# Attention with distance bins and a mixture-of-experts feed-forward: the first group's bins first, roots by logarithm and exponential, and tile 0's scores ahead of the later projections

**Profile.** One profiled execution on the slowest core, in us unless ns is written; L12 is line 12 of the kernel. 1 busy time (PEld: TensorE's weight loads), 2 busy tenths in 40 slices (PEclk: granted clock), 3 DMA queues, 4 the chain that ended last, 5 costly groups with the idle time before them and its releaser, 6 DMA issues.

```text
span 205.4 us, 6455 instructions
## 1 busy us (share of the span) xinstructions
PE 178.9 (87%) x2584; PEld 137.9 (67%) x2584; DVE 156.9 (76%) x413; ACT 109.2 (53%) x216; POOL 65.0 (32%) x120
## 2 busy tenths in 40 slices
PE   3778957899789999999999999899999779799981
PEld 2456626477676777876877866486777269699971
DVE  6589997699995796779677773798789793569466
ACT  3376883453444437444744378976860173988400
POOL 7452999100000020002000200423886867404300
PEclk9999996999999999999999999999999997999997
DMA  5993699316996468899810001010000002300007
GB/s 132 270 228 105 133 342 402 105 26 221 293 285 198 167 214 115 285 350 390 292 28 0 3 0 35 19 53 5 0 0 0 3 12 50 45 3 0 3 0 208
DMA packets 30437, 25.78 MB, mean 126 GB/s; under 512 B 8884, under 2 KB 24519, under 8 KB 30408
## 3 DMA queue, kind: packets, MB, share of 16 engines
q1 hardware_dynamic: 27032, 23.53, 38.5%
q10 hardware_dynamic: 3120, 1.31, 2.3%
q0 software_dynamic: 256, 0.52, 1.7%
HBM read 17.76 MB, written 2.36 MB: 98 GB/s over the span
## 4 chain that ended last, share of the span: by engine, by line
PE 48%; DVE 30%; ACT 7%; issue 7%; POOL 2%; DMA 2%; SPq 1%; DVEq 1%; ACTq 0%
PE pair L1219 8%; PE pair L1233 5%; PE pair L1258 5%; PE pair L1351 4%; PE pair L1246 4%; PE pair L1303 4%; DVE mx L884 4%; PE pair L1474 3%; PE pair L1490 3%; PE pair L1503 3%; DVE PR L887 2%; DVE G L1024 2%; ACT PR L661 2%; DVE early L780 2%; DMA b_rows<-in_L_xattn_bv_dram 2%
## 5 line engine op out<-in xcount | busy, mean ns | idle before, releaser
L409 POOL TENSOR_TENSOR rstd<-vare,half_neg 128x4 f32<-128x4 f32 x8 | 9.6, 1194 | 98.6 <-DVE vare L836 90.1
L661 ACT ACTIVATE PR<-PR 128x1024 f32<-128x1024 f32 x16 | 16.9, 1056 | 25.0 <-DVE PR L887 25.0
L1219 PE MATMUL pair<-BD,OH 128*128 128x64 bf16 x768 | 26.3, 196 | 1.9 <-DVE OH L802 1.8
L1219 PEld LDWEIGHTS pair<-BD,OH 128*128 128x128 bf16 x768 | 25.6, 100 | 3.4 <-DVE BD L876 2.6
L668 ACT ACTIVATE PT<-pair 128x512 f32<-128x512 f32 x32 | 17.4, 595 | 18.1 <-PE pair L1246 18.0
L884 DVE TENSOR_REDUCE mx<-pair 128x16 f32<-128x1024 f32 x16 | 19.4, 1211 | 3.0 <-PE pair L1233 2.9
L1233 PE MATMUL pair<-KD,QT 64*64 64x256 f32 x256 | 21.2, 404 | 0.1
L1258 PEld LDWEIGHTS pair<-VD,PT 128*64 128x64 f32 x512 | 16.4, 138 | 6.8 <-issue 6.8
L1246 PE MATMUL pair<-ident,PR 128*128 128x128 f32 x128 | 17.0, 276 | 3.6 <-ACT PR L661 3.3
L887 DVE TENSOR_TENSOR PR<-pair,mx 128x1024 f32<-128x1024 f32 x16 | 19.6, 1224 | 0.5
L1246 PEld LDWEIGHTS pair<-ident,PR 128*128 128x128 f32 x128 | 14.1, 141 | 6.6 <-ACT PR L661 5.8
(11 more groups left out here) (209 smaller groups left out, 363.6 us busy)
## 6 DMA issues: line engine op xcount, KB each, us to landing
BB<-bins_dram SPq DMA_DIRECT2D x16, 512.0 KB, 7.5
KD<-x2r SPq DMA_DIRECT2D x2, 2048.0 KB, 10.3
w_ei<-in_L_ffn_exp_wi_dram SPq DMA_DIRECT2D x8, 256.0 KB, 5.9
w_eo<-in_L_ffn_exp_wo_dram SPq DMA_DIRECT2D x8, 256.0 KB, 7.0
w_ei<-in_fside_BxSx_dram SPq DMA_DIRECT2D x8, 192.0 KB, 4.4
X<-in_x_dram SPq DMA_DIRECT2D x4, 256.0 KB, 6.5
KD<-KT SPq DMA_DIRECT2D x32, 32.0 KB, 2.5
x_dram<-XN SPq DMA_DIRECT2D x4, 256.0 KB, 2.9
```

The lines of the kernel that those rows point to most:

```text
L661: nc.scalar.activation(PR[:, t % 2], PR[:, t % 2], ACT.Exp).then_inc(exp_done, 1)
L1219: mm(o, OH[:, t % 2, i * P:(i + 1) * P], BD[:, s], start=(i8_ == 0 and s == 0), stop=False, skip_group_check=True)
```

**Timings so far.**

- time, median of 3: 208.0 us (207.08 to 209.37)
- profiled execution: own time, span: 207.36 us, 205.4 us
- granted TensorE clock, mean: 0.976 of full speed
- busy over the span: PE, DVE, ACT, POOL: 87%, 76%, 53%, 32%
- 0 to 32 us: busy PE, DVE, ACT: 26.2, 26.6, 19.6 us
- 32 to 40 us: busy PE, DVE, ACT; granted clock: 7.3, 5.0, 2.5 us; 0.80
- starts of the maximum (L884) of tiles 0 to 4: 37.67, 42.99, 49.54, 55.63, 59.48 us
- one operation of `negative_bins` on DVE: L789, L790, L791: 0.54, 0.53, 0.53 us
- `normalise` of one group on DVE (L780, four operations): 1.84 to 2.5 us
- load of an ACT function table after the last root (L634): 1.28 us

**Task.**

```python
def _L0_xattn_ref(query, key, value, positions, ...):      # D = 128, 16 heads of 8, 32 bins
    Q = (query @ Wq + bq)...; K = (key @ Wk + bk)...; V = (value @ Wv + bv)...
    scores = jnp.einsum('bhqd,bhkd->bhqk', Q, K) / SCALE
    diff = positions[:, :, None, :] - positions[:, None, :, :]
    dist = jnp.sqrt(jnp.sum(diff * diff, axis=-1))
    bins = jnp.clip((dist / MAX_DIST * DIST_BINS).astype(jnp.int32), 0, DIST_BINS)
    bias = dist_emb[bins].transpose(0, 3, 1, 2)
    attn = jax.nn.softmax(scores + bias, axis=-1)
    out = jnp.einsum('bhqk,bhkd->bhqd', attn, V)
    return out... @ Wo + bo

# x, ctx: (32, 64, 128) f32; positions: (32, 64, 3) f32
x = x + _L0_xattn_ref(_layernorm(x), ctx, ctx, positions, ...)
x = x + _L0_ffn_ref(_layernorm(x), ...)    # gate, the best 2 of 8 experts, selu
```

**Modification.** The positions of group 0 are loaded first, and its bins are made on DVE ahead of the rest; the stores and loads of SyncE are in another order, and the keys of group 0 are spread in two parts around the store of its bins. A root is now the exponential of half the logarithm. For groups 1 to 3 the square moves from ACT to GpSimd (POOL), the two clamps go, and ACT does five operations in `root`: logarithm, exponential, scaling with rounding, taking the rounding constant away, and a square. Only the comparison and the subtraction stay on DVE in `negative_bins`. The roots of groups 1, 2 and 3 stand in ACT's list inside tiles 0, 1 and 2, behind the copies of the transposed probabilities. PE makes tile 0's scores before the projections of x of group 1 and of the values of group 3; the projections of x of groups 2 and 3, with the normalisation on DVE and the evacuations on ACT, move into tiles 0 and 1. Banks and waits follow.

```diff
@@ -215,7 +216,7 @@
         LGB = [PTP[0], PTP[1], SPS[0], SPS[1]]
-        KB, QB = [SPS[0], SPS[1], SPS[0], SPS[1]], [SPS[2], SPS[3], SPS[2], OPS]
+        KB, QB = [SPS[0], SPS[1], SPS[3], SPS[2]], [SPS[2], OPS, MPS, MPS]
         CTP, XTP = (0, 1, 0, 0), (1, 1, 0, 1)
@@ -343,26 +345,27 @@
+            load_pos(0)
             sp.dma_start(posT[:, :], pos.rearrange("b l c -> (b l c)").rearrange("(t n) -> t n", t=T)).then_inc(d_posq, 16)
-            load_pos(0)
+            load_x(0)
             for i, v in enumerate((bq, bk, bv)):
                 sp.dma_start(brow[:, i, :], row(v)).then_inc(d_small, 16)
-            load_x(0)
-            load_x(1)
-            load_pos(1)
             load_cx(2)
-            load_x(2)
-            load_cx(3)
-            load_x(3)
-            spread_keys(0)
-            load_pos(2)
             sp.dma_start(tab[:, :], emb[0:NB, :].unsqueeze(1).broadcast_to([NB, JB, H])).then_inc(d_tab, 16)
             sp.dma_start(tab_last[:, :], emb[NB:NB + 1, :].broadcast_to([P, H])).then_inc(d_tab, 16)
+            load_x(1)
+            load_cx(3)
+            load_pos(1)
+            load_x(2)
+            load_x(3)
+            spread_keys(0, range(0, 3))
             store_bins(sp, 0)
-            load_pos(3)
+            spread_keys(0, range(3, JH))
             spread_bins(0)
+            load_pos(2)
             spread_bins(1)
             zero_keys(1)
+            load_pos(3)
             spread_bins(2)
@@ -412,15 +415,17 @@
                 pool.wait_ge(d_pos[g], 32)
-                nc.gpsimd.tensor_tensor(df[:, ts], posq[:, ts, :].unsqueeze(2).broadcast_to([P, TG, L, 3]), posk[:, ts], ALU.subtract).then_inc(df_done[1], 1)
+                link(nc.gpsimd.tensor_tensor(df[:, ts], posq[:, ts, :].unsqueeze(2).broadcast_to([P, TG, L, 3]), posk[:, ts], ALU.subtract))
+
+            def squares(g):
+
+                link(nc.gpsimd.tensor_tensor(df[:, tiles(g)], df[:, tiles(g)], df[:, tiles(g)], ALU.mult))
                 ts = tiles(g)
-                pool.wait_ge(sq_done, g + 1)
                 link(nc.gpsimd.tensor_tensor(d2[:, ts], df[:, ts, :, 0], df[:, ts, :, 1], ALU.add))
-                link(nc.gpsimd.tensor_tensor(d2[:, ts], d2[:, ts], df[:, ts, :, 2], ALU.add))
-                nc.gpsimd.tensor_scalar(d2[:, ts], d2[:, ts], 1e-30, 1e30, ALU.max, ALU.min).then_inc(d2_done[1], 1)
+                nc.gpsimd.tensor_tensor(d2[:, ts], d2[:, ts], df[:, ts, :, 2], ALU.add).then_inc(d2_done[1], 1)
@@ -445,14 +452,17 @@
             inverse_std(1)
-            distances(1)
+            squares(1)
             pool.wait_ge(stats_ready, 3)
             inverse_std(2)
+            distances(1)
             differences(2)
...
             inverse_std(3)
+            squares(2)
+            distances(2)
             differences(3)
-            distances(2)
+            squares(3)
             distances(3)
@@ -553,7 +563,8 @@
             act.wait_ge(pool_const, WARM)
-            nc.scalar.activation(junk[:, :], lnalpha[:, :], ACT.Sqrt)
+            nc.scalar.activation(junk[:, :], lnalpha[:, :], ACT.Ln)
+            link, _n = chain(act, act_c)
@@ -590,49 +601,49 @@
             def square(g):
-                act.wait_ge(*by_maker(df_done, g))
+                act.wait_ge(df_done, g + 1)
                 nc.scalar.activation(df[:, tiles(g)], df[:, tiles(g)], ACT.Square).then_inc(sq_done, 1)
             def root(g):
+
+                ts = tiles(g)
                 act.wait_ge(*by_maker(d2_done, g))
-                nc.scalar.activation(dv[:, tiles(g)], d2[:, tiles(g)], ACT.Sqrt).then_inc(root_done, 1)
+                link(nc.scalar.activation(dv[:, ts], d2[:, ts], ACT.Ln, bias=shifts[:, 0:1]))
+                last = nc.scalar.activation(dv[:, ts], dv[:, ts], ACT.Exp, scale=0.5)
+                if g >= 1:
+                    link(last)
+                    link(nc.scalar.activation(dv[:, ts], dv[:, ts], ACT.Identity, scale=NB / MAX_DIST, bias=shifts[:, 1:2]))
+                    link(nc.scalar.activation(rt[:, ts], dv[:, ts], ACT.Identity, bias=shifts[:, 2:3]))
+                    last = nc.scalar.activation(sm[:, ts], rt[:, ts], ACT.Square, scale=MAX_DIST / NB)
+                last.then_inc(root_done, 1)
...
             evac_ct(0)
+            square(0)
             act.wait_ge(d_small, 48)
...
             evac_ct(1)
-            square(0)
+            act.wait_ge(pool_const, PART)
+            root(0)
             act.wait_ge(dve_const, BIASES)
...
             values(0)
-            root(0)
+            evac_k(1)
             evac_ct(2)
-            evac_k(1)
+            evac_xt(0)
             values(1)
-            square(1)
-            evac_xt(0)
+            evac_q(0)
             evac_k(2)
             evac_ct(3)
-            evac_q(0)
             values(2)
             evac_k(3)
-            root(1)
             evac_xt(1)
+            evac_q(1)
             values(3)
-            evac_q(1)
-            square(2)
-            evac_xt(2)
-            square(3)
-            evac_q(2)
-            root(2)
-            root(3)
-            nc.scalar.activation(junk[:, :], lnalpha[:, :], ACT.Exp)
-            evac_xt(3)
@@ -659,8 +670,9 @@
                 nc.scalar.activation(PR[:, t % 2], PR[:, t % 2], ACT.Exp).then_inc(exp_done, 1)
-                if t == 0:
-                    evac_q(3)
+                if t < 2:
+                    evac_xt(2 + t)
+                    evac_q(2 + t)
                 if t >= 2:
@@ -669,6 +681,8 @@
                     aot(t - 1)
+                if t + 1 < NG:
+                    root(t + 1)
                 if t == 0:
@@ -784,9 +798,10 @@
                 dve.wait_ge(root_done, g + 1)
-                link(nc.vector.tensor_scalar(dv[:, ts], dv[:, ts], NB / MAX_DIST, 2.0 ** 23, ALU.mult, ALU.add))
-                link(nc.vector.tensor_scalar(rt[:, ts], dv[:, ts], -2.0 ** 23, None, ALU.add))
-                link(nc.vector.scalar_tensor_tensor(out=sm[:, ts], in0=rt[:, ts], scalar=(MAX_DIST / NB) ** 2, in1=rt[:, ts], op0=ALU.mult, op1=ALU.mult))
+                if g == 0:
+                    link(nc.vector.tensor_scalar(dv[:, ts], dv[:, ts], NB / MAX_DIST, 2.0 ** 23, ALU.mult, ALU.add))
+                    link(nc.vector.tensor_scalar(rt[:, ts], dv[:, ts], -2.0 ** 23, None, ALU.add))
+                    link(nc.vector.scalar_tensor_tensor(out=sm[:, ts], in0=rt[:, ts], scalar=(MAX_DIST / NB) ** 2, in1=rt[:, ts], op0=ALU.mult, op1=ALU.mult))
                 link(nc.vector.tensor_tensor(near[:, ts], sm[:, ts], d2[:, ts], ALU.is_gt))
@@ -842,30 +857,23 @@
             dve.wait_ge(d_pos[0], 32)
-            nc.vector.tensor_tensor(df[:, first], posq[:, first, :].unsqueeze(2).broadcast_to([P, TG, L, 3]), posk[:, first], ALU.subtract).then_inc(df_done[0], 1)
+            nc.vector.tensor_tensor(df[:, first], posq[:, first, :].unsqueeze(2).broadcast_to([P, TG, L, 3]), posk[:, first], ALU.subtract).then_inc(df_done, 1)
+            dve.wait_ge(pool_const, PART)
+            link(nc.vector.tensor_scalar(part_i[:, 1:2], part_i[:, 0:1], JB.bit_length() - 1, None, ALU.logical_shift_right))
+            link(nc.vector.tensor_copy(bin_f[:, :], part_i[:, 1:2]))
+            link(nc.vector.tensor_scalar(bin_id[:, :], bin_f[:, :], -1.0, None, ALU.mult))
+            link(nc.vector.reduce_sum(jmask[:, :], ident[:, :].rearrange("p (b j) -> p j b", j=JB), AX.X))
+            dve.wait_ge(sq_done, 1)
+            link(nc.vector.tensor_tensor(d2[:, first], df[:, first, :, 0], df[:, first, :, 1], ALU.add))
+            nc.vector.tensor_tensor(d2[:, first], d2[:, first], df[:, first, :, 2], ALU.add).then_inc(d2_done[0], 1)
             dve.wait_ge(bias_tr, 1)
...
             statistics(0)
-            dve.wait_ge(sq_done, 1)
-            link(nc.vector.tensor_tensor(d2[:, first], df[:, first, :, 0], df[:, first, :, 1], ALU.add))
-            link(nc.vector.tensor_tensor(d2[:, first], d2[:, first], df[:, first, :, 2], ALU.add))
-            nc.vector.tensor_scalar(d2[:, first], d2[:, first], 1e-30, 1e30, ALU.max, ALU.min).then_inc(d2_done[0], 1)
+            negative_bins(0)
             dve.wait_ge(d_wq, 16)
...
             normalise(0)
-            dve.wait_ge(pool_const, IDENT)
-            link(nc.vector.reduce_sum(jmask[:, :], ident[:, :].rearrange("p (b j) -> p j b", j=JB), AX.X))
-            negative_bins(0)
-            statistics(1)
-            statistics(2)
-            normalise(1)
-            statistics(3)
-            normalise(2)
-            dve.wait_ge(pool_const, PART)
-            link(nc.vector.tensor_scalar(part_i[:, 1:2], part_i[:, 0:1], JB.bit_length() - 1, None, ALU.logical_shift_right))
-            link(nc.vector.tensor_copy(bin_f[:, :], part_i[:, 1:2]))
-            link(nc.vector.tensor_scalar(bin_id[:, :], bin_f[:, :], -1.0, None, ALU.mult))
             dve.wait_ge(d_tab, 32)
@@ -874,9 +882,11 @@
                 nc.vector.tensor_scalar(BD[:, :, :, j], tab_h[:, :, :], jmask[:, j:j + 1], None, ALU.mult).then_inc(dve_const, 1)
```

(71 more changed lines are left out.)

**Predicted.** The prediction had waits for bins and roots bound the kernel up to tile 3, then TensorE's list. Losing 16 us in three turns and gaining 7 at the start gave 216 us, range 208 to 223.

**After the run.** Run time went up by 13.7%.

| | before | after |
|---|---|---|
| time, median of 10 | 208.26 us (205.51 to 211.01) | 235.8 us (233.85 to 237.94) |
| ratio | | 1.137, 95% interval 1.130 to 1.143 |
| span of the profiled execution | 205.4 us | 232.8 us |
| start of the maximum of tiles 0, 1, 2, 3 | 37.67, 42.99, 49.54, 55.63 us | 34.78, 51.23, 68.28, 81.08 us |
| tile 3's maximum to the end of the span | 149.8 us | 151.7 us |

The change makes the kernel 27.5 us slower. The loss is between the maxima of tiles 0 and 3: 46.3 us where it was 18.0. Some executions of a kernel are over 1.5% longer than its fastest one, and the ratios leave them out while the medians of the experiments do not. In the profile of the kernel before, TensorE is busy for 21.3 us of the first 32, not the 26.2 us of the table of before.

What follows compares the result with a forecast made beforehand.

Steps and rivals of the forecast that it cites:

- The chain through the root: Tiles 0 to 2: next maximum waits for bins and ScalarE's root behind tile t's copies; one turn about 9 us.
- The size of a turn: Tiles 0 to 2: turns of 13, 12.5 and 9 us, 34.5 together, against 18.0 before.
- The gain at the start: Before tile 0: first bins spread 4 to 5 us sooner, first maximum at 31 us, 7 us sooner.
- Nothing behind tile 3 gives it back: After tile 3: TensorE's unchanged list bounds the loop, so tile 3's delay of about 9 us stays.
- The sum: Whole kernel: 16 us lost in the turns, 7 gained at the start, tile 3 about 9 later; 216 us.
- The strongest way to the other side: First maximum at 28 us, turns 27 us together, tile 3 at 55 us, time 207 us; chance of faster 0.10.

**Why the prediction was right in direction and cause, and too small in size.**

The main cause of the loss (208.3 to 235.8 us) is the place of the roots of groups 1 to 3. They stand in ScalarE's list behind tile t's copies of the transposed probabilities, and VectorE makes the bins from them before the maximum of tile t+1, so tiles 0 to 3 run one after another instead of overlapping. Two runs show its size from both ends: the kernel before with only the late roots took 230.5 us (ratio 1.107), and the changed kernel without the late roots, which leaves their bins wrong, 217.3 us (1.037). A late root is also longer than the old one, five operations and two table loads for one operation. The loads were told apart: with the late roots alone and no load between their operations, the kernel before took 221.0 us (1.068). A late root of the old length, or the five operations ahead of the loop, was not tried.

- **The chain through the root.** The prediction said that a turn becomes maximum, subtraction, exponential, transposes, last copy, root, bins, and that tiles 0 and 1 also take in the normalisation and projection of x. The chain of waits of the kernel after has these links in tile 2's turn; in tiles 0 and 1 it goes from the subtraction through x's normalisation and projection to the transposes, and the exponential runs beside them. Moving VectorE's bin operations from before the maximum to behind the subtraction, with all work kept, brought 11.3 us back (224.5 us). Right.
- **The size of a turn**, the time from one tile's maximum to the next's. This step failed: 13, 12.5 and 9 us were forecast, 34.5 together, and 16.5, 17.1 and 12.8 were measured, 46.3 together. Four terms were too small or missing.
  - The root was priced as five operations of 0.41 us, 2.05 us, and as the kernel's second table load was taken to be gone, no load stands in the sum. In the chain each root has two loads of 1.28 us and five operations of 0.42 to 0.65 us, 5.3 us in all. Six loads in three turns are 7.7 us. With one set that holds both functions loaded at the start, seven loads go and the time falls by 8.4 us, to 227.4. In the kernel before with the late roots alone, the same edit took the ratio from 1.107 to 1.068.
  - The operations themselves were 0.6 us longer per root than the sum used, 1.8 us in three turns.
  - The transposes of the probabilities were taken at the length of the full clock, 1.09 us. In the stretches in which the chain leaves TensorE idle, the granted clock was 0.70 to 0.74, where the kernel before had 1.00. The transposes took 1.7, 1.7 and 1.98 us in the three turns, 2.1 us more together; while the last ones ran it was 0.50, the lower of its two levels, 1.2 GHz.
  - The transposes, copy and projection of x were put at about 3 us. They took 2.8 us in tile 0's turn and 3.9 in tile 1's, 0.9 more, where the projection of q ran at the lower level too: 2.07 us instead of 1.12.
  - The four terms are 12.5 us, and 11.8 were missing: the sum had 0.7 us of room elsewhere, in part in the normalisation, taken as 2 us and measured as 2.6 in tile 0's turn and 1.1 in tile 1's.
- **The gain at the start.** This step failed too: the first maximum was forecast at 31 us and came at 34.8, 2.9 us sooner than before and not 7. The transfer that spreads the first bins over the partitions was issued at 24.1 us, later than before (22.8) and not 4 to 5 us earlier. The transposed positions are now loaded third, and TensorE's first work waits for them until 7.4 us instead of 2.7; the root of group 0 has a table load between its two operations; one bin operation took 1.93 us instead of 0.52, while GpSimd ran its differences beside it; five of the eight key copies, 3.6 us of issue, stand between store and spread. The 2.9 us were won behind that: the bias table was ready at 21.9 us instead of 31.3 and the first one-hot matrix at 29.2 us instead of about 31.8. Tile 0's scores were done at 32.3 us, but the maximum stood behind the second one-hot matrix, whose bins came at 32.7 us, and the statistics of group 2.
- **Nothing behind tile 3 gives it back.** Right, and a little worse: from tile 3's maximum to the end the span is 1.9 us longer. Of these, 1.6 come at once: from tile 4's maximum to tile 5's it is 8.1 us instead of 6.5, and from 81 to 90 us the granted clock is still 0.62.
- **The sum.** The forecast had tile 3 at 65.5 us and it came at 81.1: 3.8 us from the start and 11.8 from the turns. Those 15.6 and the 1.9 at the end put on 216 give 233.5 us, against 235.8 measured and 234.7 in the profiled execution. The 216 is itself below its own parts: 31 + 34.5 put tile 3 at 65.5 us, 9.9 later than before, and with the 208.0 of before that is 217.9. From there the sum is 235.4 us.
- **The strongest way to the other side** needed a first maximum at 28 us and turns of 27 us together. Even without the late roots, the turns were 28.4 us together and the first maximum came at 34.6.

The projections of x that moved into tiles 0 and 1 share in the loss, but less: without late roots the changed kernel is still 3.7% slower than the one before (1.8 to 5.6%). In its first turn VectorE spends 4.0 us on the moved normalisation and statistics and waits 1.9 us for tile 2's bins. How the 3.7% divide among projections, load order, GpSimd's work and clock was not tried.

On the table loads, the Trainium skill (ScalarE: Activation LUTs, "Table sets: the hidden batching unit") says that a logarithm followed by an exponential needs one load, since the set `natural_log_exp_and_others` has both. The trace of the changed kernel disagrees: each of its four roots had a load between logarithm and exponential, and the three later ones another ahead of the logarithm. With that set loaded explicitly at the start no further load was placed, so the set does hold both functions, but it was not chosen when nothing was said. The same page ("What ACT_TABLE_LOAD costs") gives about 2.66 us for a switch, with a drain of about 1.38 us beside the load. Here the row of a load is 1.28 us and the next operation starts 0.02 us behind it; seven loads less were 8.4 us, 1.2 us each, so this kernel's trace shows no such drain.

**What to carry to other kernels.**

Work that is moved out of a prologue into a pipelined loop should not stand between two tiles on two engines' lists: before placing it, follow one tile's list on each engine and see whether the next tile's first operation waits for the end of this one's. When a function is replaced by two others, look at the compiled list for table loads before counting operations, and load the set that holds both by name. A chain that leaves TensorE idle should be priced with TensorE's steps at their length at the lower clock.

**What the runs showed of the hardware that was not expected.**

- Left to itself, the program got a table set for the logarithm that lacks the exponential, and eight loads; with the joint set loaded first it got one.
- The same spread of bins (512 KB) took 3.8 to 12.6 us from issue to landing in one kernel, with a median of 6.7 us.
- Of the root's five ScalarE operations on 128x256 elements, the three that write a contiguous tile took 0.42 to 0.51 us and the two that write every third element of the interleaved tile 0.63 (L616) and 0.54 us (L617). In each kind, one whose bias is read from a tile took 0.09 us longer than one without: 0.51 against 0.42 and 0.63 against 0.54. The stride was not tried by itself.
- Some VectorE operations took longer while GpSimd worked beside them. In the changed kernel the four operations of the normalisation took 2.57 us from 37.2 us on, with GpSimd busy, and 1.11 us from 53.6 us on, with GpSimd idle; a one-hot comparison took 1.90 us at 42.4 and 0.75 at 54.7. So work moved to GpSimd was not free for VectorE in tile 0's turn. No run tried this by itself.
